# Warm-up products from a tile of zeros: twelve of them and not eight, and six more behind the first incidence product

## The chip, the cores and the metric

One Trainium2 chip, 8 cores, all running the same program, each on its own share of the graphs (8 pairs of graphs a core). The metric is the device time of the slowest core in microseconds (us), which holds the span from the first to the last instruction and a little around it. No data passes between the cores; a core that is late alone sets the time.

## What is computed

128 graphs of 128 nodes with 256 features go through four graph layers, each followed by a residual sum and a layer norm. Cut to what matters:

```python
x = layernorm(x + relu(concat(x, adj @ x / deg) @ W.T))          # layer 0
x = layernorm(x + softmax(w) * (x @ Wv))                         # layer 1, w from q.(adj @ k)
# layer 2: H = (adj != 0), Be = 1/H.sum(1), Dn = 1/(H @ w)
#   conv(x) = Dn * (H @ (Be * (H.T @ (x @ W)))) + b, twice with relu and norm between
x = layernorm(x + conv2(norm(relu(conv1(x)))) + x)
x = layernorm(x + relu(sum of three hops of x over a softmax-like transition))   # layer 3
```

## The kernel before, in words

Each core works in pairs of graphs (0 to 7). Matmuls on numbers of full width are made from three products of rounded halves, `hi*hi + hi*lo + lo*hi` (function `three`, lines 806 to 808). The order of every engine's work is written out by hand: `PE_ORDER`, `DVE_ORDER`, `ACT_ORDER`, `POOL_ORDER` and `SP_ORDER` (SP issues all DMAs). A word such as `mixer:0@0` in `PE_ORDER` is task, pair and PSUM bank. An engine takes its tasks strictly in that order and waits on semaphores for their inputs.

The stretch that the change touches is the start. GpSimd (POOL) sets constants: the memset of `ident` (L636), others (L637 to L647), and an affine select that makes `ident` the identity (L649). TensorE (PE) waits for eleven of these steps, then does 8 warm-up products of `ident` by `ident` into bank 0, whose results nobody reads (L791). Each stands in the trace as two records. Behind them in PE's order come:

- `mixer:0` (L958), the first incidence product H.T·H/Be of both graphs of pair 0. It needs `adjT_in`, the scaled incidence that VectorE (DVE, L1442, L1448) and ScalarE (ACT, L1213, L1215) make of it.
- `neighbors:0`, the first of the three-part products (L806 to L808). It needs the split weights `split_wb:0` and the split `xT` of pair 0.

ACT's order there is `round_adjT:0 scale_inc:0 round_first_b:0 round_first_a:0 copy_mixer:0 round_mixer:0 round_wb:0 round_wa:0`. So the rounding of the weights (L1097) stands behind the copy of the mixer product (L1222) and its rounding (L1172), and needs the weights' DMA (`units_middle<-in_w`, L610; SP's third DMA). DVE then splits the weights (L1320), and PE starts `neighbors:0`.

From there on PE goes through `PE_ORDER` to the last products `zero_a:7` and `zero_b:7`; what follows them is a short tail on DVE, ACT and POOL and the last stores. `take` (called by each PE task) waits until the earlier user of the same bank has been read.

Of the kernel before, what the change touches and what calls it, by code (L numbers as in the profile page):

```python
# [12 lines left out]
P = 128  # L13
PAIR = 2
GROUP = 2

WARM_UPS = 8
BANKS = 8


SLOTS = dict(xT_in=4, adjT_in=4, adj_in=4, x_in=2, masks_in=2, adj_c=2, y_out=4)

PE_ORDER = """
    mixer:0@0 neighbors:0@1 self:0@2 aggregate:0@3 neighbors:1@4 neighbors:2@5 neighbors:3@6 aggregate:1@7 aggregate:2@0
    self:1@1 self:2@3 self:3@2 aggregate:3@4 mixer:1@5 mixer:2@6 mixer:3@7 neighbors:4@1 neighbors:5@0 neighbors:6@3
    aggregate:4@5 make_g:0@6 neighbors:7@1 flip_x1:0@7 aggregate:5@0 mixer:4@3 self:4@4 self:5@2 aggregate:6@5 mixer:5@6
    keys:0@1 flip_x1:1@7 make_scores:0@3 weigh:0@4 mixer:6@6 mixer:7@1 keys:1@3 flip_x1:2@7 self:6@4 self:7@6 weigh:1@0
# [149 lines left out]
    neighbors="split_xwb", self="add_x1", aggregate="scale_agg", flip_x1="split_x1T", keys="copy_keys", weigh="reduce_w",  # L177
# [90 lines left out]
def count(task, pair):  # L268

    if task in GROUPED:  # L270
        return pair // GROUP + 1
    return RANK[task, 0 if task in ONCE and (task, pair) not in RANK else pair]


def in_order(order):

    return [(word.split(":")[0], Turn(int(word.split(":")[1].split("@")[0]))) for word in order.split()]


def run(order, tasks):  # L280
    for task, t in in_order(order):
        tasks[task](t)


def plan(order):

    place, before, last = {}, {}, {}
    for word in order.split():
        if "@" in word:
            turn, number = word.split("@")  # L290
            user = turn.split(":")[0], int(turn.split(":")[1])
            place[user] = int(number)
            before[user] = last.get(place[user])
            last[place[user]] = user
    return place, before
# [14 lines left out]

def graph_layers(nc, nodes, nodes_t, w0, wqk, wv1, w1, w2, wk, wk_two, wv3, vectors_in, b1, b2, ab, bk, out):
    PAIRS, _, _ = nodes.shape
    N = P
    FC = wv1.shape[1]
# [9 lines left out]
    with ctx:  # L324
        def sb(name, shape, dt=F32):
            return ctx.enter_context(nc.sbuf_tensor(name, [P] + shape, dt))

        def sem(name):
            return ctx.enter_context(nc.semaphore(name))

        banks = [ctx.enter_context(nc.psum_tensor(f"bank{i}", [P, 512], F32)) for i in range(BANKS)]
        BANK, BEFORE = plan(PE_ORDER)
# [12 lines left out]
        ident, mean_ones = sb("ident", [P]), sb("mean_ones", [P])  # L345
        b1_all, b2_all, beta_all = sb("b1_all", [H]), sb("b2_all", [F]), sb("beta_all", [F])
        score_bias, bias_all = sb("score_bias", [2]), sb("bias_all", [F])
        minus_half, minus_one, eps_col, ab_all = sb("minus_half", [PAIR]), sb("minus_one", [PAIR]), sb("eps_col", [PAIR]), sb("ab_all", [1])
        eps_degree = sb("eps_degree", [PAIR])
        GAMMA, BETA, BV, AW, MASK = 0, HC, 2 * HC, 2 * HC + FC, 2 * HC + 3 * FC  # L350
# [4 lines left out]
        def slots(name, shape):  # L355
# [13 lines left out]
        PLANS = {size: plan(order) for size, order in UNIT_ORDER.items()}  # L369
        units = {size: sb(f"units_{size}", [1 + max(place.values()), WIDTH[size]], UNIT_DT[size])  # L370
                 for size, (place, _) in PLANS.items()}
        SIZE = {name: size for size, names in READERS.items() for name in names}

        def unit(name, shape, at=0):

            size, dims = SIZE[name], "abcd"[:len(shape)]
            length = 1
            for extent in shape:
                length *= extent

            def of_turn(t):
                whole = units[size][:, PLANS[size][0][name, t.pair], at:at + length]
                return whole.rearrange(f"p ({' '.join(dims)}) -> p {' '.join(dims)}", **dict(zip(dims, shape)))
            return of_turn
# [19 lines left out]
        mixer = unit("mixer", [PAIR, N])  # L404
# [62 lines left out]
        together = {name: sem(name) for name in TOGETHER}  # L467
        S = {task: together[SHARED[task]] if task in SHARED else sem(f"{task}_done") for task in TASKS}
        LOADED = {task: sem(f"{task}_done") for task, _ in in_order(SP_ORDER) if task in ONCE}
        zeroed = sem("zeroed")  # L470
        sent, fetched = ({name: [sem(f"{name}_{what}{i}") for i in range(2)] for name in BY_BLOCKS if BY_BLOCKS[name]} for what in ("sent", "fetched"))
        scratch = {name: nc.dram_tensor(f"{name}_turned", [max(1, len(pairs)), P, PAIR, FC, 4, 32], F32, kind="Internal").ap()
                   for name, pairs in BY_BLOCKS.items()}
# [43 lines left out]
        def of(buffer, t):  # L517
            return buffer(t)
# [4 lines left out]
        def bank_of(task, t):  # L523
            return banks[BANK[task, t.pair]]
# [108 lines left out]

        @block.gpsimd
        def _(pool):
            pool.memset(ident[:, :], 0.0).then_inc(zeroed, 1)  # L636
            pool.memset(minus_half[:], -0.5).then_inc(zeroed, 1)  # L637
            pool.memset(minus_one[:], -1.0).then_inc(zeroed, 1)
# [146 lines left out]
        @block.tensor  # L785
        def _(pe):

            pe.wait_ge(zeroed, 11)

            for _ in range(WARM_UPS):  # L790
                pe.matmul(banks[0][:, 0:P], ident[:, :], ident[:, :], start=True, stop=True)  # L791

            def wait_split(name, t):
                task = f"lower_{name}T" if t.pair in BY_BLOCKS[name] else f"split_{name}T"
# [1 line left out]

            def take(t, task):

                if BEFORE[task, t.pair]:
                    user, pair = BEFORE[task, t.pair]  # L800
                    pe.wait_ge(S[BANK_READ[user]], count(BANK_READ[user], pair))
                return bank_of(task, t)

            def three(dst, rows, columns, start, stop):

                pe.matmul(dst, rows[0], columns[0], start=start, stop=False)  # L806
                pe.matmul(dst, rows[0], columns[1], start=False, stop=False)  # L807
                return pe.matmul(dst, rows[1], columns[0], start=False, stop=stop)  # L808
# [21 lines left out]
            def make_g(t):  # L830

                bank = take(t, "make_g")
                pe.wait_ge(LOADED["load_g"], 16 * 2)
                for r in range(FC):
                    for c in range(FC):
                        last = pe.matmul(halves(bank)[:, r], wqT_in[:, c, r * P:(r + 1) * P], wkT_in[:, c, :],  # L836
                                         start=c == 0, stop=c == FC - 1)
                last.then_inc(S["make_g"], 1)

            def make_mean(t):  # L840

                bank = take(t, "make_mean")
                pe.wait_ge(S["weigh_w2"], count("weigh_w2", 0))
                for half, rows in enumerate((gamma_w2, beta_w2)):
                    last = pe.matmul(halves(bank)[:, half], mean_ones[:], rows[:], start=True, stop=True)
                last.then_inc(S["make_mean"], 1)
# [124 lines left out]
            def hidden_graph(b, task):  # L971
                def go(t):
                    bank = take(t, task)
                    pe.wait_ge(S["split_w1"], count("split_w1", 0))
                    pe.wait_ge(S["split_zT"], t.done())
                    for c in range(FC):
                        last = three(bank[:, :], (of(zT_hi, t)[:, c, b], of(zT_lo, t)[:, c, b]),
                                     (w1_hi[:, c, :], w1_lo[:, c, :]), c == 0, c == FC - 1)
                    last.then_inc(S[task], 1)
                return go  # L980
# [92 lines left out]
            def zero_graph(b, task):  # L1073
                def go(t):
                    bank = take(t, task)[:, 0:F]
                    pe.wait_ge(S["lower_hop"], t.done())
                    three(bank, (of(edgesT_hi, t)[:, b], of(edgesT_lo, t)[:, b]), (of(hop_hi, t)[:, b], of(hop_lo, t)[:, b]),
                          True, True).then_inc(S[task], 1)
                return go

            run(PE_ORDER, dict({"self": self_product}, zero_a=zero_graph(0, "zero_a"), zero_b=zero_graph(1, "zero_b"), make_g=make_g, make_mean=make_mean, make_scores=make_scores,
                neighbors=neighbors, aggregate=aggregate,
                flip_x1=flip_x1, keys=keys, weigh=weigh, spread=spread, gather_w=gather_w, values=values,
                mixer=mixer_product, mix=mix, hidden_a=hidden_graph(0, "hidden_a"), hidden_b=hidden_graph(1, "hidden_b"),
# [563 lines left out]
```

## Time and profile before

| | us |
|---|---|
| time, median of 3 runs (lowest, highest) | 210.47 (210.45, 210.73) |
| the profiled execution's own time | 210.57 |
| its span on the slowest core (core 7) | 208.8 |
| spans of the eight cores | 206.5 to 208.8 |
| PE busy on the slowest core | 195.8 (94%) |

The trace is one execution; it can be read on each of the eight cores. Times in it count from the core's first instruction. A timeline row gives start, duration, engine, source line, operation, output and inputs and a count, and in brackets how long the engine had been idle and what ended that. Matmuls are pipelined: their durations overlap, and the distance from one start to the next tells the rate. For a product of 256 columns that distance is 0.21 us at TensorE's lower clock of 1.2 GHz and 0.12 us at its higher one of 2.4 GHz.

### The profile page before, as it was taken

To read this page: it belongs to the slowest core of one execution; us is meant where nothing else is said; L and a number is where in the kernel's file an instruction comes from. 1 tells how busy PE (TensorE), PEld (TensorE's weight loads), DVE (VectorE), ACT (ScalarE), POOL (GpSimd) and SP (SyncE) were. 2 spreads that over 40 slices of the span, in tenths; PEclk is the share of its full clock that TensorE was granted. 3 is DMA by queue.
4 is the path that set the end of the run, shared out by engine and by line. 5 is a ranking of instruction groups with operands and counts; after the bars stand their busy time and mean duration, and the time that the engine had idled before them with its cause. 6 is when DMAs were issued, how large, how long until landed. Compare 5 with 4: busy or idle time off the path is not lost.

```text
span 208.8 us, 4768 instructions; the slowest of 8 cores (206.5 to 208.8 us)
## 1 busy us (share of the span) xinstructions
PE 195.8 (94%) x1505; PEld 188.9 (90%) x1505; DVE 160.4 (77%) x527; ACT 146.5 (70%) x322; POOL 146.8 (70%) x259
## 2 busy tenths in 40 slices
PE   4599999999999999999999999999999999999940
PEld 4599999999999988999899889999999999999930
DVE  1527467887558599985899789986599995998994
ACT  5438989999992798755883984385339977757522
POOL 5268999999999989169584930287957494765783
PEclk9999999999999999999999999999999999999995
DMA  4899984768200000000000000001000023011004
GB/s 129 235 284 291 240 212 109 214 138 245 81 25 5 0 2 3 0 0 3 2 2 3 0 0 0 5 0 39 16 0 3 0 82 99 27 55 50 23 27 151
DMA packets 10260, 14.61 MB, mean 70 GB/s; under 512 B 1398, under 2 KB 5884, under 8 KB 10236
## 3 DMA queue, kind: packets, MB, share of 16 engines
q1 hardware_dynamic: 10236, 14.31, 24.2%
q8 instruction: 12, 0.20, 0.4%
q14 instruction: 12, 0.10, 0.2%
HBM read 12.21 MB, written 2.10 MB: 69 GB/s over the span
## 4 chain that ended last, share of the span: by engine, by line
PE 91%; DVE 5%; POOL 1%; issue 1%; ACT 1%; POOLq 0%
PE bank L806 24%; PE bank L808 23%; PE bank L807 23%; PE bank L927 4%; PE bank L968 3%; PE bank L826 3%; PE bank L987 3%; PE bank L958 2%; PE bank L791 2%; PE bank L1037 1%; PE bank L836 1%; DVE y_out L1536 1%; DVE stats L1373 1%; DVE y_out L1546 0%; DVE y_out L1553 0%
## 5 line engine op out<-in xcount | busy, mean ns | idle before, releaser
L806 PE MATMUL bank<-w_hi,units_split 128*128 128x256 f32 (+1 forms) x160 | 51.5, 322 | 2.3 <-DVE w_lo L1320 2.3
L808 PE MATMUL bank<-w_hi,units_split 128*128 128x256 f32 (+1 forms) x160 | 49.8, 311 | 0.0
L807 PE MATMUL bank<-w_lo,units_split 128*128 128x256 f32 (+1 forms) x160 | 49.7, 311 | 0.0
L806 PEld LDWEIGHTS bank<-w_hi,units_split 128*128 128x128 f32 x160 | 31.3, 196 | 3.6 <-DVE w_lo L1320 2.6
L808 PEld LDWEIGHTS bank<-w_hi,units_split 128*128 128x128 f32 x160 | 31.2, 195 | 1.5
L807 PEld LDWEIGHTS bank<-w_lo,units_split 128*128 128x128 f32 x160 | 31.3, 196 | 1.0
L737 POOL TENSOR_TENSOR rstd<-variance_eps,minus_half 128x2 f32<-128x2 f32 x39 | 27.3, 700 | 3.1
L1148 ACT ACTIVATE units_middle<-units_middle,offset,rstd 128x256 f32<-128x256 f32 x48 | 26.0, 594 | 3.2 <-POOL offset L740 3.0
L1358 DVE TENSOR_TENSOR units_split<-bank,units_split 128x512 fp32r<-128x512 f32 x32 | 21.7, 684 | 7.1 <-ACT units_split L1138 6.7
L1373 DVE BATCH_NORM_STATS2 stats<-units_middle 128x6 f32<-128x256 f32 x48 | 17.4, 410 | 2.7 <-POOL units_middle L761 2.7
L806 PE MATMUL bank<-wk_hi,units_split 128*128 128x256 f32 x64 | 18.4, 288 | 0.0
L807 PE MATMUL bank<-wk_lo,units_split 128*128 128x256 f32 x64 | 18.0, 282 | 0.0
L808 PE MATMUL bank<-wk_hi,units_split 128*128 128x256 f32 x64 | 18.0, 281 | 0.0
L1172 ACT ACTIVATE units_split<-units_middle 128x512 fp32r<-128x512 f32 x16 | 10.1, 631 | 7.9 <-DVE units_middle L1485 5.6
L713 POOL TENSOR_TENSOR units_split<-units_middle,units_split 128x512 fp32r<-128x512 f32 x8 | 10.4, 1304 | 7.3 <-ACT units_split L1172 7.2
L691 POOL TENSOR_TENSOR units_split_half<-units_narrow,units_split_half 128x256 fp32r<-128x256 f32 x8 | 5.9, 738 | 13.1 <-ACT units_split_half L1172 13.1
L806 PE MATMUL bank<-units_split,units_split_half 128*128 128x256 f32 x48 | 14.3, 299 | 0.2 <-POOL units_split L713 0.2
L767 POOL TENSOR_TENSOR units_middle<-units_middle,b_all 128x512 f32<-128x512 f32 x8 | 10.2, 1289 | 5.8 <-ACT units_middle L1228 5.8
L735 POOL TENSOR_TENSOR mean_minus<-moments,minus_one 128x2 f32<-128x2 f32 x31 | 6.5, 211 | 10.7 <-DVE moments L1381 10.5
L1138 ACT ACTIVATE units_split<-bank 128x512 fp32r<-128x512 f32 x16 | 9.5, 597 | 6.4 <-PE bank L968 3.8
L808 PE MATMUL bank<-units_split,units_split_half 128*128 128x256 f32 x48 | 13.7, 285 | 0.0
L807 PE MATMUL bank<-units_split,units_split_half 128*128 128x256 f32 x48 | 13.7, 284 | 0.0
(177 smaller groups left out, 668.2 us busy)
## 6 DMA issues: line engine op xcount, KB each, us to landing
xT_in<-in_nodes_t SPq DMA_DIRECT2D x8, 256.0 KB, 7.0
x_in<-in_nodes SPq DMA_DIRECT2D x8, 256.0 KB, 4.1
out<-y_out SPq DMA_DIRECT2D x7, 256.0 KB, 2.0
adjT_in<-in_nodes_t SPq DMA_DIRECT2D x8, 128.0 KB, 6.7
adj_in<-in_nodes_t SPq DMA_DIRECT2D x8, 128.0 KB, 6.7
masks_in<-in_nodes SPq DMA_DIRECT2D x8, 128.0 KB, 5.8
adj_c<-in_nodes_t SPq DMA_DIRECT2D x8, 128.0 KB, 3.5
units_wide<-in_w SPq DMA_DIRECT2D x2, 512.0 KB, 4.4
```

Source lines behind the costliest of these rows:

```text
L713: pool.tensor_tensor(flat(of(hop_lo, t)), flat(of(hop_whole, t)), flat(of(hop_hi, t)).bitcast(F32), ALU.subtract)\
L737: last = pool.tensor_tensor(rstd[:, norm, t.pair], variance_eps[:, norm, t.pair], minus_half[:], ALU.pow)
L767: pool.tensor_tensor(of(x2_twice, t), of(x2_twice, t), b2_all[:].unsqueeze(1).broadcast_to([P, PAIR, F]), ALU.add)\
L806: pe.matmul(dst, rows[0], columns[0], start=start, stop=False)
L807: pe.matmul(dst, rows[0], columns[1], start=False, stop=False)
L808: return pe.matmul(dst, rows[1], columns[0], start=False, stop=stop)
L927: last = pe.matmul(bank[:, b * N:(b + 1) * N], of(keysT, t)[:, c, b], whole[:, c, b], start=c == 0, stop=c == FC - 1)
L1138: act.activation(as_row(of(dst, t)), bank_of(source, t)[:, 0:width], ACT.Copy)\
L1148: last = act.activation(x, x, ACT.Identity, bias=offset[:, norm, t.pair, b:b + 1], scale=rstd[:, norm, t.pair, b:b + 1])
L1172: act.activation(flat(of(hi, t)), flat(of(full, t)), ACT.Copy).then_inc(S[task], 1)
L1358: dve.tensor_tensor(as_row(of(lo, t)), bank_of(source, t)[:, 0:width], as_row(of(hi, t)).bitcast(F32), ALU.subtract)\
L1373: last = dve.bn_stats(stats[:, norm, t.pair, b], of(NORMED[norm], t)[:, b])
```

## The change

Three edits. A tile `warm` of 128x128 zeros is set by a memset that is now POOL's first of the program's own; the warm-up products read it and wait for it alone, and there are 12. PE's wait for the other constants now stands behind the warm-ups. A new PE task `keep_warm:0@1`, 6 products of `warm` by `warm` into bank 1, stands between `mixer:0` and `neighbors:0`; `neighbors:0`, which uses the same bank, doesn't wait for it beyond PE's own order.

```diff
-WARM_UPS = 8
+WARM_UPS = 12
+KEEP_WARM = (6,)
@@ PE_ORDER
-    mixer:0@0 neighbors:0@1 self:0@2 aggregate:0@3 ...
+    mixer:0@0 keep_warm:0@1 neighbors:0@1 self:0@2 aggregate:0@3 ...
@@
+        warm = sb("warm", [P])
-        zeroed = sem("zeroed")
+        zeroed, warm_zeroed = sem("zeroed"), sem("warm_zeroed")
@@ gpsimd
+            pool.memset(warm[:], 0.0).then_inc(warm_zeroed, 1)
             pool.memset(ident[:, :], 0.0).then_inc(zeroed, 1)
@@ tensor
+            pe.wait_ge(warm_zeroed, 1)
+            for _ in range(WARM_UPS):
+                pe.matmul(banks[0][:, 0:P], warm[:], warm[:], start=True, stop=True)
             pe.wait_ge(zeroed, 11)
-            for _ in range(WARM_UPS):
-                pe.matmul(banks[0][:, 0:P], ident[:, :], ident[:, :], start=True, stop=True)
+            def keep_warm(t):
+                for _ in range(KEEP_WARM[t.pair]):
+                    pe.matmul(bank_of("keep_warm", t)[:, 0:P], warm[:], warm[:], start=True, stop=True)
@@ take
-                if BEFORE[task, t.pair]:
+                if BEFORE[task, t.pair] and BEFORE[task, t.pair][0] != "keep_warm":
@@
-            run(PE_ORDER, dict({"self": self_product}, ...
+            run(PE_ORDER, dict({"keep_warm": keep_warm, "self": self_product}, ...
```

## Rows read from the trace of the kernel before

**Rows 1.** The page of core 7, chain that ended last: share by engine.
```profile
PE 91%; DVE 5%; POOL 1%; issue 1%; ACT 1%; POOLq 0%
```

**Rows 2.** The list of cores: span and mean granted clock.
```profile
core 0: 207.8 us, clock 0.977
...
core 3: 206.5 us, clock 0.990
...
core 6: 208.1 us, clock 0.983
core 7: 208.8 us, clock 0.987
```

**Rows 3.** Timeline of core 7, its start: start us, us, engine, line, operation.
```profile
0.72 1.28 ACT L1131 ACT_TABLE_LOAD   x1 [0.72 <-PEq L1641]
0.72 0.20 POOL L636 MEMSET ident<- 128x128 f32 x1 [0.29 <-POOLq L1641]
...
0.86 0.10 POOL L637 MEMSET minus_half<- 128x2 f32 x1
...
2.34 0.29 POOL L649 TENSOR_SCALAR_AFFINE_SELECT ident<-ident 128x128 f32<-128x128 f32 x1 [0.25 <-POOL bias_pick L647]
...
2.69 3.79 PE L791 MATMUL bank<-ident 128*128 128x128 f32 x16 [2.69 <-POOL ident L649]
...
3.59 0.72 POOL L685 TENSOR_TENSOR units_split_half<-adjT_in,units_split_half 128x256 fp32r<-128x256 f32 x1 [0.73 <-ACT units_split_half L1131]
...
4.03 0.68 ACT L1215 ACTIVATE units_inc<-units_narrow,edge_inv 128x128 f32<-128x128 f32 x2
...
6.27 1.07 PE L958 MATMUL bank<-units_inc,units_narrow 128*128 128x129 f32 x4
...
7.37 0.39 ACT L1222 ACTIVATE units_narrow<-bank 128x256 f32<-128x256 f32 x1 [2.04 <-PE bank L958]
...
8.11 1.13 ACT L1097 ACTIVATE w_hi<-units_middle 128x512 fp32r<-128x512 f32 x2
```

**Rows 4.** Timeline of core 7, PE alone: the first three-part products, and where their distance falls.
```profile
9.61 0.58 PE L806 MATMUL bank<-w_hi,units_split 128*128 128x256 f32 x1 [2.27 <-DVE w_lo L1320]
...
15.32 0.41 PE L808 MATMUL bank<-units_split,units_split_half 128*128 128x256 f32 x1
15.53 0.32 PE L806 MATMUL bank<-units_split,units_split_half 128*128 128x256 f32 x1
15.69 0.28 PE L807 MATMUL bank<-units_split,units_split_half 128*128 128x256 f32 x1
```

**Rows 5.** Timeline of core 0, PE alone: first product, and both changes of distance.
```profile
9.60 0.39 PE L806 MATMUL bank<-w_hi,units_split 128*128 128x256 f32 x1 [2.27 <-DVE w_lo L1320]
...
10.66 0.42 PE L808 MATMUL bank<-w_hi,units_split 128*128 128x256 f32 x1
10.88 0.42 PE L806 MATMUL bank<-w_hi,units_split 128*128 128x256 f32 x1
...
14.07 0.28 PE L806 MATMUL bank<-units_split,units_split_half 128*128 128x256 f32 x1
```

**Rows 6.** Timeline of core 3, PE alone: first product, and the next two.
```profile
9.61 0.38 PE L806 MATMUL bank<-w_hi,units_split 128*128 128x256 f32 x1 [2.28 <-DVE w_lo L1320]
9.83 0.28 PE L807 MATMUL bank<-w_lo,units_split 128*128 128x256 f32 x1
9.95 0.29 PE L808 MATMUL bank<-w_hi,units_split 128*128 128x256 f32 x1
```

**Rows 7.** Timeline of core 2, PE alone: warm-ups and first incidence product.
```profile
2.69 3.43 PE L791 MATMUL bank<-ident 128*128 128x128 f32 x16 [2.69 <-POOL ident L649]
5.95 0.61 PE L958 MATMUL bank<-units_inc,units_narrow 128*128 128x129 f32 x4
```

**Rows 8.** Timeline of core 6, PE and ACT: first product, rounding of its weights.
```profile
8.62 0.63 ACT L1097 ACTIVATE w_hi<-units_middle 128x512 fp32r<-128x512 f32 x1 [0.74 <-DMA units_middle<-in_w]
...
10.03 0.58 PE L806 MATMUL bank<-w_hi,units_split 128*128 128x256 f32 x1 [3.01 <-DVE w_lo L1320]
```

**Rows 9.** Tile of the first weights, cores 7, 0, 6: issue at 1.63 to landing.
```profile
DMA to landing us min/median/max: 3.6/3.6/3.6
...
DMA to landing us min/median/max: 5.6/5.6/5.6
...
DMA to landing us min/median/max: 7.0/7.0/7.0
```

**Rows 10.** The chain in order of time, core 7: transposes, eight records of 128 columns.
```profile
45.12 1.00 PE bank L927 x8
46.12 0.90 PE bank L958 x8
```

More of the change, by code:

```diff
@@ L23 @@
 PE_ORDER = """
-    mixer:0@0 neighbors:0@1 self:0@2 aggregate:0@3 neighbors:1@4 neighbors:2@5 neighbors:3@6 aggregate:1@7 aggregate:2@0
+    mixer:0@0 keep_warm:0@1 neighbors:0@1 self:0@2 aggregate:0@3 neighbors:1@4 neighbors:2@5 neighbors:3@6 aggregate:1@7 aggregate:2@0
     self:1@1 self:2@3 self:3@2 aggregate:3@4 mixer:1@5 mixer:2@6 mixer:3@7 neighbors:4@1 neighbors:5@0 neighbors:6@3
@@ L1079, in zero_graph @@
                 return go
-            run(PE_ORDER, dict({"self": self_product}, zero_a=zero_graph(0, "zero_a"), zero_b=zero_graph(1, "zero_b"), make_g=make_g, make_mean=make_mean, make_scores=make_scores,
+            run(PE_ORDER, dict({"keep_warm": keep_warm, "self": self_product}, zero_a=zero_graph(0, "zero_a"), zero_b=zero_graph(1, "zero_b"), make_g=make_g, make_mean=make_mean, make_scores=make_scores,
                 neighbors=neighbors, aggregate=aggregate,
```

## The prediction

> **What bounds the kernel now.** Read first the page's chain that ended last: PE holds 91% of it [rows 1], and from 9.6 us on it hardly pauses. So the end moves with two things alone: when the first three-part product starts, and how long PE then runs at the lower clock. Next the list of cores: same program, yet 206.5 to 208.8 us, and the slowest alone is the time [rows 2]. The timelines of PE's start, core by core, show why.
>
> - Core 3 starts `neighbors:0` at 9.61 and stands 0.12 us from product to product at once, 2.4 GHz [rows 6]. It ends at 206.5.
> - Core 0 starts at 9.60 fast, goes to 0.21 us a product (1.2 GHz) at 10.66 and back at 14.07 [rows 5]. It ends at 207.8: this slow stretch costs 207.8 - 206.5 = 1.3 us. Four further cores show such a stretch (1, 2, 4, 5), core 2 from its first product on.
> - Core 7 starts at 9.61 and is slow until 15.5 [rows 4]. It costs 208.8 - 206.5 = 2.3 us. Its clock never rose in the warm-ups.
> - Core 6 starts 0.42 later, at 10.03, since its weights land late (ACT waited 0.74 for them, [rows 8]), and is slow for 3.3 us: 208.1.
>
> What ends last before `neighbors:0` is the chain mixer end, copy, rounding, rounding of the weights, split: 7.34, 7.37, 8.11, 9.61 [rows 3, 4], 2.27 us after the mixer; or the weights' landing plus 1.41 (8.62 to 10.03, [rows 8]). The landings lie 3.6 to 7.0 us behind an issue at 1.63, so at 5.2 to 8.6; four of eight are at 5.6 or more [rows 9].
>
> **When the clock rises and falls.** Rises seen: core 2's sixteen records take 3.43 and not 3.79 us and its mixer 0.61 and not 1.07 [rows 7, 3], so it rose at some 5.6, 2.9 us after PE's start at 2.69. The longest that unbroken work went on slowly is core 7's: 9.61 to 15.53, 5.9 us [rows 4]; its 2.69 to 7.34 (4.65 us) didn't do. Falls seen: after an idle gap of 2.27 (core 0) to 3.01 us (core 6), but not after the same gap on core 3 [rows 5, 8, 6].
> The Trainium skill ("TensorE: Matmul & The Clock Gate", Part 1) says that the moment of the rise isn't tied to the kernel's start and differs from run to run of one kernel. By that the eight cores are eight draws, and the time is the worst of them; the eight traces agree: warm-ups at 2.69 on all, rises from 5.6 to 15.5. Its section "Why this matters for your kernels" has the clock fall only after gaps longer than any here, by which the fallen case below would drop out and 208.7 be all but certain; core 0's fall after 2.27 us is against it, and the measurement decides.
>
> **The change part by part.**
>
> *Start of the warm-ups.* The memset of `warm` takes the place of `ident`'s at 0.72 and lasts 0.20. PE started 0.06 behind the affine select's end (2.34 + 0.29 = 2.63, then 2.69), so now at 0.72 + 0.20 + 0.06 = 0.98: 1.71 earlier. The other memsets move by the 0.14 from L636's start to L637's, and end some 0.6 before POOL's next work at 3.59 [rows 3]: nothing. That PE is ready at 0.98 no row shows directly; ACT at 0.72 was released by PE's own sequencer, so I take 0.98 and keep 2.69 as the other end.
>
> *Four more products.* Slowly, eight took 2.69 to 6.27 = 3.58 [rows 3]; 16 records, so 0.22 each. Twelve take 3.58 + 8 x 0.22 = 5.34, to 6.32, against 6.27 now. On a core whose clock is slow throughout, `mixer:0` moves by +0.05, and with it what follows. The operands are ready at 4.71 (4.03 + 0.68), up to 5.75 on the core with the latest `adjT`. The wait for the constants behind them costs nothing: done by 2.8.
>
> *Unbroken work.* From 0.98 through mixer (4 records, 0.9) and keep-warms (12 records, 12 x 0.21 = 2.5 slow) PE works until 6.32 + 0.85 + 2.5 = 9.7 if it stays slow. That is 8.7 us, more than the 5.9 of the longest wait for a rise. So every core rises between 0.98 + 2.9 = 3.9 and 0.98 + 5.9 = 6.9, ahead of its first three-part product. No core repeats core 7: 2.3 us are gone there.
>
> *What the six cost.* A fast record of 128 columns is 0.11 us (0.90/8, [rows 10]; nearest row for a product of full width). Rise at 6.9: (6.9 - 1.1)/0.21 = 27 of 40 records are done, 13 x 0.11 later it is 8.3. Rise at 3.9: 13 done, 27 x 0.11 = 3.0, end 6.9 (the mixer at some 5.6). `neighbors:0` is queued behind them, but can't start before mixer end + 2.27, that is 9.2 in the late case and 7.9 in the early one. So they cost nothing, hidden by ACT's and DVE's chain. Without that cover (clock still slow) they end at 9.7 to 9.8 and push `neighbors:0` by 0.2.
>
> *The earlier mixer.* Where the clock rises before 6.3 the mixer ends 0.6 to 1.7 earlier and `neighbors:0` follows as far as the weights are there (core 5 does so already, 9.00). It helps cores with early weights, which won't be the slowest.
>
> *Sum.* The slowest core is now the one with the latest weights. As core 6: first product 10.03, no slow stretch: core 3's 206.5 + (10.03 - 9.61) = 206.9. From core 6's side: 208.1 - 1.3 = 206.8. I take 206.9. The profiled execution has 210.57 - 208.8 = 1.77 us outside the span, so 206.9 + 1.8 = 208.7. It was 0.10 above the median of the runs shown; that I leave inside the rounding. Gain 1.8 us, 0.9%.
>
> **Rivals.**
>
> *A core still falls.* Idle between keep-warms and `neighbors:0` is 9.2 - 8.3 = 0.9 us for a late rise, but for an early rise with late weights 9.2 - 6.9 = 2.3 (landing 7.8 and 1.41) or 10.03 - 6.9 = 3.1: as long as the gaps after which cores fell. Price 1.3 us on that core. With first product at 9.2 it is 206.1 + 1.3 = 207.4, 209.2 as a time; at 9.6 it is 209.6, and on the core with the latest weights 208.1 + 1.8 = 209.9. Against it: it wants both on one core; half of the cores have early weights and start at 7.9 to 8.8. For it: one of eight is enough.
>
> *Weights land early on all cores.* Then the slowest is a core of late rise, mixer end 7.0, first product 9.2: 206.1 to 206.5, time 208.1. Against: seen once in eight is a landing 0.7 behind the next.
>
> *Warm-ups start late or the slow core stays.* If PE isn't ready until near 2.69 and rises only around 8.6, the mixer ends at some 8.6, the first product is at 10.9, and 206.5 + 1.3 = 207.8, time 209.6. If besides it falls or rises late, some 210.3: no change.
>
> *Slower: zeros don't raise the clock.* If products of nothing but zeros counted for less than `ident`'s, PE would be slow through all eighteen, `neighbors:0` at 9.8, and any core could then wait core 7's 5.9 us. The core with late weights does it from 10.03: 208.8 + 0.42 = 209.2, time 211.0. It decides as soon as the rise doesn't come before the first product on the latest core. Against it: `ident` is zero in 127 of 128 places and raised the clock on core 2 in the midst of the warm-ups [rows 7].
>
> **How the numbers follow.** Forecast 208.7: 0.47. A core falls (209.2 to 209.9): 0.33. Early weights (208.1): 0.10. Late start or no change (209.6 to 210.3): 0.07. Slower (211.0): 0.03. This kernel's measurement tells 0.2% (0.42 us) from no change. Faster: 0.47 + 0.33 + 0.10 less 0.02 from the top of the falls = 0.88; same 0.09; slower 0.03. The range must hold the forecast, the early weights and nearly all of the falls: 208.0 to 210.0.
>
> **What would show it.** Warm-ups: 24 records from 0.98. On every core `neighbors:0`'s products 0.12 us apart from the start; the slowest core is one whose ACT row L1097 waits for the DMA; all spans within 206.9. A core with rows 0.21 us apart for 3.4 us behind 10 us shows the fall. The forecast is wrong if the first warm-up is much later than 1.0, if a core starts `neighbors:0` slowly, or if PE shows new waits at 12 to 20 us on cores that start at 8 us.

## The result, and the profile after

The changed kernel takes 208.38 us (median of 6 runs, 208.19 to 210.01), beside 210.83 us (210.45 to 211.11) for the kernel before in the same number of runs: a ratio of 0.9897, 95% interval 0.9865 to 0.9929. That is 1% faster, by 2.4 us; 208.7 and a gain of 1.8 us were forecast. Five of the six runs lie within 0.24 us. The sixth is at 210.01, with core 0 at 208.2 and all others at 207.2 or less; core 0's mean granted clock was 0.978 in it, that of every other core in the six runs 0.985 to 0.993. Ratios and ranges in this document leave out executions of 227 to 235 us, in which cores of one die had a mean granted clock of 0.81 to 0.85 over the whole run.

The list of cores, profiled execution of the changed kernel (208.38 us): all eight now end within 0.5 us, where they were 2.3 apart [rows 2].

```profile
core 0: 206.2 us, clock 0.987
core 1: 206.5 us, clock 0.988
core 2: 206.1 us, clock 0.990
...
core 4: 206.6 us, clock 0.990
core 5: 206.1 us, clock 0.985
core 6: 206.6 us, clock 0.986
core 7: 206.3 us, clock 0.988
```

The timeline of PE on core 7, which lost most before [rows 3, 4]. L796 are the warm-ups, L970 the mixer product, L803 the keep-warms, L818 to L820 the three-part products (L806 to L808 before).

```profile
0.98 5.49 PE L796 MATMUL bank<-warm 128*128 128x128 f32 x24 [0.98 <-POOL warm L640]
6.26 0.94 PE L970 MATMUL bank<-units_inc,units_narrow 128*128 128x129 f32 x4
7.04 1.50 PE L803 MATMUL bank<-warm 128*128 128x128 f32 x12
9.48 0.39 PE L818 MATMUL bank<-w_hi,units_split 128*128 128x256 f32 x1 [0.94 <-DVE w_lo L1332]
9.70 0.28 PE L819 MATMUL bank<-w_lo,units_split 128*128 128x256 f32 x1
9.82 0.28 PE L820 MATMUL bank<-w_hi,units_split 128*128 128x256 f32 x1
```

The warm-ups begin at 0.98 and their 24 records are slow throughout (5.49 us). The mixer product's four records take 0.94 and not 1.07, so the clock rose in them, and the twelve of the keep-warms are fast (1.50 us). The idle time ahead of the first three-part product is 0.94 and not 2.27 us, and the products behind it are 0.12 us apart at once, where core 7 had gone on at 0.21 until 15.5.

Two cores share the last place, for different reasons. Core 6, its ACT timeline and then the first product on PE:

```profile
6.89 0.72 ACT L1137 ACTIVATE units_split<-xT_in 128x256 fp32r<-128x256 f32 x2 [1.60 <-DMA xT_in<-in_nodes_t]
7.52 0.36 ACT L1234 ACTIVATE units_narrow<-bank 128x256 f32<-128x256 f32 x1
...
8.24 1.13 ACT L1109 ACTIVATE w_hi<-units_middle 128x512 fp32r<-128x512 f32 x2
```

```profile
9.74 0.38 PE L818 MATMUL bank<-w_hi,units_split 128*128 128x256 f32 x1 [1.45 <-DVE w_lo L1332]
```

Its mixer was over at 6.95, but ACT stood at the rounding of `xT` of pair 0, which comes ahead of the mixer's copy in its order, until that DMA landed. Core 4 had an early start, first product at 8.36. The timeline of PE and then of DVE, core 4:

```profile
8.36 0.39 PE L818 MATMUL bank<-w_hi,units_split 128*128 128x256 f32 x1 [0.94 <-DVE w_lo L1332]
...
23.27 1.50 PE L970 MATMUL bank<-units_inc,units_narrow 128*128 128x129 f32 x12
25.44 0.36 PE L818 MATMUL bank<-w_hi,units_split 128*128 128x256 f32 x1 [0.67 <-POOL units_split L686]
```

```profile
20.17 0.80 DVE L1399 TENSOR_REDUCE degree<-adj_in 128x2 f32<-128x256 f32 x2 [2.68 <-DMA adj_in<-in_nodes_t]
```

DVE waited 2.68 us for `adj` of pairs 1 and 2, issued at 10.5 and landed 9.4 to 9.6 us later; POOL's splits of `xT` (L686) stand behind work that needs those degrees, and PE waited for them. That wait doesn't stand among PE's of the other seven cores. The same place on core 6:

```profile
24.47 1.50 PE L970 MATMUL bank<-units_inc,units_narrow 128*128 128x129 f32 x12
25.73 0.36 PE L818 MATMUL bank<-w_hi,units_split 128*128 128x256 f32 x1
```

Core 4 was 1.38 us ahead of core 6 at the first product, 1.20 at these mixer products, and 0.29 behind them.

### The profile page after: what moved, and what is told of

The parts are those of the page before. It is cut to its first block, busy times and chain, and to the rows that moved or that the text cites. A ratio compares the mean times of both kernels' runs of the same rounds, so it can differ in the third digit from the quotient of the medians.

```text
span 206.6 us, 4810 instructions; the slowest of 8 cores (206.1 to 206.6 us)
## 1 busy us (share of the span) xinstructions
PE 195.9 (95%) x1525; PEld 188.6 (91%) x1525; DVE 160.4 (78%) x527; ACT 146.4 (71%) x322; POOL 146.9 (71%) x260
## 4 chain that ended last, share of the span: by engine, by line
PE 81%; DMA 5%; DVE 5%; SPq 4%; POOL 2%; issue 1%; POOLq 0%
PE bank L818 22%; PE bank L819 21%; PE bank L820 21%; DMA adj_in<-in_nodes_t 5%; PE bank L939 4%; PE bank L980 3%; PE bank L838 3%; PE bank L999 3%; SPq L614 2%; SPq L562 1%; PE bank L970 1%; PE bank L1049 1%; PE bank L848 1%; SPq L558 1%; POOL units_middle L766 1%
## 5 line engine op out<-in xcount | busy, mean ns | idle before, releaser
L818 PE MATMUL bank<-w_hi,units_split 128*128 128x256 f32 (+1 forms) x160 | 50.3, 314 | 1.6 <-DVE w_lo L1332 0.9
L819 PE MATMUL bank<-w_lo,units_split 128*128 128x256 f32 (+1 forms) x160 | 48.7, 305 | 0.0
L820 PE MATMUL bank<-w_hi,units_split 128*128 128x256 f32 (+1 forms) x160 | 48.7, 304 | 0.0
L818 PEld LDWEIGHTS bank<-w_hi,units_split 128*128 128x128 f32 x160 | 30.2, 189 | 3.0 <-DVE w_lo L1332 1.1
L820 PEld LDWEIGHTS bank<-w_hi,units_split 128*128 128x128 f32 x160 | 30.1, 188 | 1.4
L819 PEld LDWEIGHTS bank<-w_lo,units_split 128*128 128x128 f32 x160 | 30.2, 188 | 1.0
L818 PE MATMUL bank<-wk_hi,units_split 128*128 128x256 f32 x64 | 18.4, 288 | 0.0
L820 PE MATMUL bank<-wk_hi,units_split 128*128 128x256 f32 x64 | 18.0, 282 | 0.0
L818 PE MATMUL bank<-units_split,units_split_half 128*128 128x256 f32 x48 | 14.4, 300 | 0.2 <-POOL units_split L718 0.2
L820 PE MATMUL bank<-units_split,units_split_half 128*128 128x256 f32 x48 | 13.5, 282 | 0.0
L1488 DVE SCALAR_TENSOR_TENSOR units_wide<-bank,dn_col,b_all 128x512 f32<-128x512 f32 x16 | 11.6, 742 | 1.7 <-PE bank L820 1.6
```

Of the source, the lines that this page charges most:

```text
L1488: dve.scalar_tensor_tensor(of(hidden, t)[:, b], bank_of(product, t)[:, :], dn_col[:, t.pair, b:b + 1], b1_all[:], ALU.mult, ALU.add).then_ ...
```

## The experiments

Kernels of one group ran on one chip, beside runs of the kernel before on it. Chips differ (the medians of before are 210.81, 211.62 and 212.60), so only ratios are compared between groups, and a small difference of ratios between two chips is weaker evidence than one within a group.

### First group: which part does it, and do zeros matter (before: 210.81)

**Warm-ups alone.** The twelve from zeros at 0.98, without keep-warms.

```diff
-    mixer:0@0 keep_warm:0@1 neighbors:0@1 ...
+    mixer:0@0 neighbors:0@1 ...
```

> The twelve warm-ups from zeros at 0.98 us, no keep-warms behind the incidence product. Theory (the clock rises early on every core, but the idle gap ahead of the first three-part product lets it fall again; the keep-warms close that gap): the gap is 2.3 to 3 us again, several cores show about 3.4 us of products 0.21 us apart from about 10 us on at 1.3 us each, slowest span 207.8 to 208.3, time 209.7 to 210.3, a ratio to before of 0.995 to 1.0. Rival (the early rise and the earlier mixer are what counts, the keep-warms are idle ornament): as the changed kernel, 208.2 to 208.8, no slow products.

Measured: ratio 0.9982 (0.9960 to 1.0005), 210.55 us; the runs spread from 209.49 to 211.29. This is the theory's ratio, and no gain clear of noise. PE on core 4, where the clock rose at the end of the warm-ups and fell again behind an idle gap of 2.27 us:

```profile
6.08 0.61 PE L970 MATMUL bank<-units_inc,units_narrow 128*128 128x129 f32 x4
8.96 0.39 PE L818 MATMUL bank<-w_hi,units_split 128*128 128x256 f32 x1 [2.27 <-DVE w_lo L1332]
...
9.52 0.41 PE L818 MATMUL bank<-w_hi,units_split 128*128 128x256 f32 x1
...
12.71 0.28 PE L818 MATMUL bank<-w_hi,units_split 128*128 128x256 f32 x1
```

Cores 0, 6 and 7 fell as well, core 7 before its first product. Cores 1, 2, 3 and 5 didn't, and core 3 had the longest gap of all:

```profile
0.98 4.35 PE L796 MATMUL bank<-warm 128*128 128x128 f32 x24 [0.98 <-POOL warm L640]
...
9.09 0.39 PE L818 MATMUL bank<-w_hi,units_split 128*128 128x256 f32 x1 [3.14 <-DVE w_lo L1332]
...
11.95 0.28 PE L820 MATMUL bank<-w_hi,units_split 128*128 128x256 f32 x1
```

So an early start gives every core its rise (the latest at some 7.2) and hardly any time: the gap gives it back. And the length of the gap alone doesn't tell who falls. Over all the traces of this case twelve cores fell, behind gaps of 1.92 to 3.01 us; six with gaps of 2.23 to 3.14 us did not; of the cores with a gap under 1.8 us none did.

**Keep-warms alone.** The eight warm-ups of the identity at 2.69, and six keep-warms of the identity.

```diff
-    mixer:0@0 neighbors:0@1 ...
+    mixer:0@0 keep_warm:0@1 neighbors:0@1 ...
+KEEP_WARM = (6,)
```

> The kernel before with its eight warm-ups of the identity at 2.69 us, and six keep-warms (of the identity as well) behind the first incidence product. Theory: unbroken work goes from 2.69 to 9.6 us even if it is slow, 6.9 us, more than the 5.9 us of the longest slow stretch seen, so every core rises by 8.6 us and the gap left is under 1.5 us; mixer as late as before. Slowest span 206.5 to 207.0, time 208.2 to 208.8: nearly the whole gain. Rival (the early start is what counts): cores rise as late as before and the time is 210 to 210.8.

Measured: ratio 0.9921 (0.9904 to 0.9939), 209.23 us, spans 206.1 to 206.8. PE on core 5, where the clock rose in the keep-warms (1.95 us and not 1.50):

```profile
6.27 1.07 PE L964 MATMUL bank<-units_inc,units_narrow 128*128 128x129 f32 x4
7.13 1.95 PE L797 MATMUL bank<-ident 128*128 128x128 f32 x12
9.61 0.38 PE L812 MATMUL bank<-w_hi,units_split 128*128 128x256 f32 x1 [0.54 <-DVE w_lo L1326]
```

All eight cores were fast from the first product on; on five of them (3 to 7) the clock rose only in the keep-warms. So these do two things: they keep PE at work until the clock rises, and they shorten the gap behind it. The keep-warms alone give 0.8%, the whole change 1.0%, and the intervals of the two overlap; the time is 0.4 us over the theory's upper end. Whether the earlier start adds the rest, by first products at 8.1 to 9.7 where they are at 9.0 to 9.6 here, is not shown.

**Ones for zeros.**

```diff
-            pool.memset(warm[:], 0.0).then_inc(warm_zeroed, 1)
+            pool.memset(warm[:], 1.0).then_inc(warm_zeroed, 1)
```

> The changed kernel with the warm tile set to 1.0 and not to 0. Theory (what TensorE multiplies doesn't matter to the clock here): the same as the changed kernel, 208.2 to 208.8, ratio 0.99, the warm-up rows fall from 0.22 to 0.11 us apart at moments spread from 4 to 7 us as with zeros. Rival (zeros count for less, the rise comes later with them): rises and mixer earlier with ones on all cores by half a us or more and no fallen core in any run.

Measured: ratio 0.9901 (0.9881 to 0.9921), 208.77 us. The warm-ups last 4.40 to 5.49 us on the eight cores, with zeros in the changed kernel 4.38 to 5.49. Core 2, with ones:

```profile
0.98 4.40 PE L796 MATMUL bank<-warm 128*128 128x128 f32 x24 [0.98 <-POOL warm L640]
```

No difference between ones and zeros shows, in the time or in when the clock rises.

**Twelve keep-warms.** `KEEP_WARM = (12,)`.

> The changed kernel with 12 keep-warms and not 6. The one run of it at 210.01 us had a core at 208.2 us. Theory (that core rose early, had its inputs late, and fell in the gap): 12 more records of 0.11 us close the gap by 1.3 us; on a core that rises late they end at 9.7 us against a first product at 9.2 to 9.5, so cost up to 0.4 us there. No run above 209.3, median 208.4 to 208.8. Rival (the slow run has another cause): a run of about 210 still turns up, or the median rises by over 0.5 us since the keep-warms stand in front of the first product.

Measured: ratio 0.9902 (0.9885 to 0.9920), 208.74 us, runs 208.32 to 208.99; no run near 210, though five runs can't exclude a rare one. PE on core 7:

```profile
7.03 2.84 PE L803 MATMUL bank<-warm 128*128 128x128 f32 x24
9.63 0.37 PE L818 MATMUL bank<-w_hi,units_split 128*128 128x256 f32 x1
```

No idle is left on this core, and the first product is at 9.63 where core 7 of the changed kernel, equally late in its rise, had 9.48: 0.15 us for a closed gap. Cores 3 and 5 kept gaps of 0.77 and 0.51. The slowest core, core 0 with 207.2, waited on PE for 0.4 us later, for the DMA of `in_wqk`.

### Second group: the bounds of what is left (before: 211.62)

**The changed kernel again.**

> The changed kernel itself, on the chip and beside the runs of the three that follow. Theory and rival agree: a ratio to before near 0.99 (208.2 to 208.9), now and then a run near 209.5 to 210 when a core with late inputs falls.

Measured: ratio 0.9901 (0.9884 to 0.9919), runs 209.39 to 209.70. The same gain in a second place. In its trace cores 0 to 3 end 1.0 to 2.1 us behind the others; the last section shows their clock.

**No warm-ups at all.** `WARM_UPS = 0`, no keep-warms.

> No warm-ups and no keep-warms at all. Theory (what is gained is clock alone, worth about 1.3 us for 3.4 us of slow products and 2.3 for 6): the mixer runs at its operands, some 4.8 us, neighbors:0 starts at 7.9 to 10 as inputs allow, slowly, for 3.5 to 6.5 us. Early cores gain up to 1.7 us by the start and lose up to 2.7 by the clock; the core with late inputs starts at 9.5 to 10 and is slow for up to 6: span 208.0 to 209.2, time 209.8 to 211.0, about the kernel before. Rival (warm-ups are worth more than their delay of the mixer, the clock stays low long): 212 or more.

Measured: ratio 0.9973 (0.9957 to 0.9989), runs 210.47 to 211.80: faster than the kernel before. PE on core 1, the slowest:

```profile
5.26 1.20 PE L970 MATMUL bank<-units_inc,units_narrow 128*128 128x129 f32 x4 [5.26 <-ACT units_inc L1227]
10.09 0.58 PE L818 MATMUL bank<-w_hi,units_split 128*128 128x256 f32 x1 [3.63 <-DVE w_lo L1332]
...
13.46 0.37 PE L818 MATMUL bank<-w_hi,units_split 128*128 128x256 f32 x1
13.66 0.28 PE L819 MATMUL bank<-w_lo,units_split 128*128 128x256 f32 x1
```

The mixer runs at its operands and so 1 us earlier, other cores start `neighbors:0` at 8.3 to 9.4, and all are slow until 12.3 to 14.5. The time is as the theory has it. The eight warm-ups of before bought a clock that most cores lost again, and paid for it with a later mixer: on this chip a loss of 0.6 us.

**Weights first.** ACT rounds and DVE splits the first weights ahead of the mixer's copy.

```diff
-    ... round_first_a:0 copy_mixer:0 round_mixer:0 round_wb:0 ...
+    ... round_first_a:0 round_wb:0 copy_mixer:0 round_mixer:0 ...
-    ... split_first_a:0 make_dn:0 split_wb:0 ...
+    ... split_first_a:0 split_wb:0 make_dn:0 ...
```

> The changed kernel with ACT's rounding of the first weights, and DVE's splitting of them, moved ahead of the copy and rounding of the mixer product, so neighbors:0 no longer waits 2.27 us behind the mixer. Theory (from here the inputs bound the start: xT and weights landing, and later adj, landing 8 to 9.6 us behind its issue): neighbors:0 starts up to 0.8 us earlier on cores whose inputs are there, but the slowest core, whose inputs are late, gains 0 to 0.3, and early cores meet the wait for adj's degrees near 20 to 25 us: time 208.1 to 208.8, within 0.3 us of the changed kernel. Rival (the chain behind the mixer is the bound on every core): 0.6 to 0.8 us less, 207.5 to 207.8.

Measured: ratio 0.9873 (0.9851 to 0.9894), runs 208.66 to 209.35, all below those of the changed kernel on that chip (209.39 to 209.70), in the mean 0.5 us. First products at 7.2 to 9.3. PE on core 6, and what PE waited for later:

```profile
6.65 1.50 PE L803 MATMUL bank<-warm 128*128 128x128 f32 x12
7.91 0.36 PE L818 MATMUL bank<-w_hi,units_split 128*128 128x256 f32 x1
```

```profile
PE bank L818 <- DVE units_split L1370: 0.8, 1, 0.8
PE bank L818 <- DVE w_lo L1328: 0.5, 1, 0.5
```

It starts 1.8 us ahead of the 9.74 of the changed kernel's latest core and gives 1.3 of it back in two waits. The slowest cores, 0 and 1 with 207.5, start at 9.02 and 9.34 behind idle gaps of 0.70 and 1.39, with their inputs late. The gain lies between what the two theories said: the chain behind the mixer bounded some cores and the inputs others.

**`adj` ahead of `wv`.** SP's loads of `adj` for pairs 1 and 2 before `load_wv:0 load_two:0`.

> The changed kernel with SP's loads of adj for pairs 1 and 2 issued ahead of those of wv and of the two weights. Theory (cores that start early lose their lead waiting for the degrees of adj, as core 4 did with 0.9 us at 25 us): adj lands 2 to 3 us earlier, that wait goes, and the slowest core is one that started late, 206.4 or so: 0.1 to 0.4 us less than the changed kernel. Rival (the wait on adj hits no core that sets the time, or wv becomes the next late transfer): no change within 0.1 us, or a PE wait on wv_lo near 30 to 40 us and 0.3 us or more slower.

Measured: ratio 0.9928 (0.9900 to 0.9956), runs 209.31 to 211.03, three of six over 210.4; neither the theory's gain of 0.1 to 0.4 us nor a loss clear of noise. Its profiled execution (209.48) caught a fall. PE on core 6:

```profile
0.98 4.39 PE L796 MATMUL bank<-warm 128*128 128x128 f32 x24 [0.98 <-POOL warm L640]
5.70 0.69 PE L970 MATMUL bank<-units_inc,units_narrow 128*128 128x129 f32 x4 [0.33 <-ACT units_inc L1227]
...
9.64 0.39 PE L818 MATMUL bank<-w_hi,units_split 128*128 128x256 f32 x1 [1.92 <-DVE w_lo L1332]
...
11.20 0.42 PE L820 MATMUL bank<-w_hi,units_split 128*128 128x256 f32 x1
...
14.36 0.28 PE L820 MATMUL bank<-units_split,units_split_half 128*128 128x256 f32 x1
```

An early rise (4.39 us for the warm-ups and not 5.49), late inputs, a gap of 1.92, and a slow stretch from 11 to 14.3: the forecast's case of a fallen core, caught in the kernel with six keep-warms. Whether the loads' order hurts as well the fourth kernel below asks.

### Third group: combinations (before: 212.60)

**Eight warm-ups, six keep-warms.** `WARM_UPS = 8`, the rest as changed.

> The changed kernel with 8 warm-ups and not 12. Theory (the unbroken work is what must be long enough; the warm-ups beyond the mixer's operands only delay the mixer): on cores whose clock is still slow the mixer starts at some 4.8 us and not 6.3, the keep-warms end at 6.7 to 8.3, the first product is where inputs allow, 8 to 9.6; but with late inputs the gap is 2 to 3 us again, so falls turn up in a part of the runs: median 0.2 to 0.8 us above the changed kernel's ratio of 0.990, ratio 0.991 to 0.994, runs spread by over 1 us. Rival (the earlier mixer is worth more): ratio 0.986 to 0.989.

Measured: ratio 0.9883 (0.9866 to 0.9901), from three runs of 209.79 to 210.38. A fourth took 212.98 and is not in the ratio: core 3 alone needed 211.1 us, at a mean granted clock of 0.983, the highest of its eight, and there is no trace of it. By the ratio the rival is right: the theory's 0.991 to 0.994 lies outside. Eight warm-ups look no worse than twelve, but the kernel with twelve didn't run on this chip, and three runs are few. The mechanism of the theory is there: core 7 fell (rise in the warm-ups, first product at 9.94, a gap of 2.62, slow from 11.1 to 14.3), and was the slowest at 208.0. Core 1 shows something else:

```profile
5.46 0.68 PE L970 MATMUL bank<-units_inc,units_narrow 128*128 128x129 f32 x4 [0.70 <-ACT units_inc L1227]
```

Its warm-ups were slow to their end (3.78 us), its mixer fast (0.68 us): the clock rose although PE had just been idle for 0.70 us.

**Weights first, twelve keep-warms.**

> The order with the weights first, and 12 keep-warms. Theory (inputs bound the first product, keep-warms only cover the gap): no core falls; on cores that rise at 7 us the keep-warms end at 9.5 and hold the first product back by 0.5 us against six of them: ratio 0.987 to 0.990, runs within 0.6 us of each other. Rival (falls still cost the version with six): ratio 0.985 to 0.987.

Measured: ratio 0.9879 (0.9862 to 0.9896), runs 209.71 to 210.51. No gap and no fall on any core; first products at 8.3 to 9.6, those of the late risers held back by the keep-warms. The ratio is the theory's, the runs spread by 0.8 and not 0.6; against six keep-warms in that order (0.9873, on another chip) no gain shows.

**Weights first, eight warm-ups, twelve keep-warms.**

> The order with the weights first, 8 warm-ups and 12 keep-warms: the mixer at its operands, 4.8 us and later, work unbroken until some 8 us. Theory (both the start at the inputs and the covered gap): first product 7.7 to 9.2 us on all cores, none falls save where inputs come after 9.5: ratio 0.984 to 0.988, the best of all. Rival (the start is not the bound any more, adj and the rounding behind it are): no better than with the weights first alone, 0.987 to 0.989, with PE waits of 0.5 us or more between 10 and 26 us.

Measured: ratio 0.9894 (0.9871 to 0.9917), runs 209.57 to 211.09. The theory's ratio is missed, the rival's (up to 0.989) lies in the interval, but its reason isn't what held the slowest core. PE and one row of DVE on core 5, the slowest with 209.3:

```profile
0.98 3.79 PE L796 MATMUL bank<-warm 128*128 128x128 f32 x16 [0.98 <-POOL warm L640]
5.54 1.20 PE L970 MATMUL bank<-units_inc,units_narrow 128*128 128x129 f32 x4 [0.77 <-ACT units_inc L1227]
6.53 4.40 PE L803 MATMUL bank<-warm 128*128 128x128 f32 x24
...
8.87 0.69 DVE L1332 TENSOR_TENSOR w_lo<-units_middle,w_hi 128x512 fp32r<-128x512 f32 x1 [1.21 <-ACT w_hi L1109]
...
10.69 0.36 PE L818 MATMUL bank<-w_hi,units_split 128*128 128x256 f32 x1
```

Eight warm-ups are over before the mixer's operands are there. Here PE was idle for 0.77 us, the rise came late in the keep-warms (4.40 us; slow throughout they would be 5.1, fast 2.8), and PE went through all of them while the inputs waited: the split weights were there at 9.56, the first product is at 10.69. Core 7, idle for 0.63, was the same (4.31 us, first product at 10.45). So keep-warms do cost time where the clock stays slow, some 1.1 us here.

**`adj` ahead of `wv`, twelve keep-warms.**

> The order with adj loaded ahead of wv, and 12 keep-warms. With six, three of six runs were at 210.5 to 211.0 and its profile had one core fall. Theory (those three runs are falls, of chance and not of the loads' order): no run over 0.7 us above the fastest, ratio 0.989 to 0.991. Rival (adj ahead of wv makes late weights the bound): the runs spread as before and the ratio stays 0.992 to 0.995.

Measured: ratio 0.9886 (0.9871 to 0.9902), four runs of 210.05 to 210.42. With the gap nearly closed (at most 1.09 us, on core 6) no core fell and the spread is gone. That speaks for falls in the three runs over 210.4 of that order with six, and doesn't show them: they have no trace, and the one fall that was caught stands in a run of 209.48. Late rises can spread the runs without any fall, too, as the 1.5 us of the kernel above show, whose trace has none. The order of these loads made nothing faster than the others.

## Why the prediction was right, and where it was not

- **Start of the warm-ups at 0.98**: measured to the digit on all cores. On a core that has not risen the mixer begins behind the twelve at 6.26 (6.32 forecast).
- **Every core rises by 6.9**: the latest did within the mixer, begun at 6.26; in other traces of kernels with twelve warm-ups the latest rose at some 7.2, a little past the bound. That it takes unbroken work, as the sum supposes, is not shown. For it: two cores with an idle PE of 0.63 and 0.77 us rose only at some 9.6, late in their keep-warms. Against it: core 1 of the kernel with eight warm-ups and six keep-warms rose across an idle 0.70 us, and cores 0, 1, 3 and 4 of the kernel before were slow to the end of their mixer (1.07 us) and fast at the first product, with 2.27 us of idle between.
- **The six cost nothing**: they end fast, and an idle 0.94 us or more is left behind them on all eight cores. The uncovered case, estimated at 0.2 us for six, was met only in another kernel: with twelve behind eight warm-ups it was some 1.1 us.
- **The slowest core starts with late inputs, 206.9**: measured 206.6, first product at 9.74 and not 10.03. Core 3's 206.5 before, plus 9.74 less 9.61, is 206.6: the sum holds with the true start in it. But the step named the wrong gate, the weights' landing. It was `xT` of pair 0, whose rounding stands ahead of the mixer's copy on ACT, that held core 6. ACT waited for it on five of the eight cores (0, 1, 3, 5, 6), and on three of them (3, 5, 6) the gap was longer for it than the 0.94 us of the chain behind the mixer. The first weights held nobody: on cores 2 and 4 ACT waited for the second tile of them, behind the first product's. That a core late by another input came out 0.3 us from the forecast is in part luck.
- **"It helps cores with early weights, which won't be the slowest"**: this step failed. Core 4 started at 8.36 and tied for the last place. Of its lead of 1.38 us over core 6, 0.91 was lost at the one wait behind `adj` (1.20 ahead of it, 0.29 behind), the rest in smaller parts that no row shows singly. The forecast's time survived, since both reasons end near 206.6. Nor did half of the cores start at 7.9 to 8.8: only cores 2 and 4 did (8.13, 8.36), the others at 9.09 to 9.74.
- **A core still falls**: the run at 210.01 fits its 209.9. It has no trace, but the granted clock of its slowest core, 0.978, is that of the fallen cores 0, 1 and 4 of the kernel before (0.977 and 0.978). The two falls caught with six keep-warms (cores of the kernels with `adj` ahead and with eight warm-ups) were an early rise with late inputs, as said. That a gap is as long as those after which cores fell doesn't decide it alone: a gap of 3.14 us left one core up, 1.92 brought one down. The rule of the Trainium skill that was weighed ahead ("TensorE: Matmul & The Clock Gate", "Why this matters for your kernels") warns of gaps of more than some 3 us. The 3.01 us of core 6 before lies at that limit, but eleven of the twelve falls came after 1.92 to 2.79 us, and here the measurement decides against it.
- **Zeros don't raise the clock**: out, by the ones.
- What the forecast didn't see in the kernel before: it spoke of 1.3 to 2.3 us lost by a slow stretch, and the kernel without warm-ups shows that its eight warm-ups were a loss on balance.

## What to carry to other kernels

Warm-ups are worth what is still fast when the real work starts: carry them through every wait until the operands of the first long product are there, and look at the idle gap ahead of it before adding warm-ups at the front. In a program on eight cores look at all of them; the clock's rise comes at another moment on each, and the worst draw is the time. More of them isn't better: twelve keep-warms closed the gap for 0.15 us on a core whose clock had risen, and cost some 1.1 us on one where it had not. When the clock is settled, the next bound is the order in which the first inputs land and are rounded: moving the weights' rounding ahead gave another 0.5 us.

## What the hardware showed that was not expected

On the second and third chip the cores of a die had a third granted level, 0.81, under full load. The stretches of the changed kernel, second group, core 0 and then core 4 (columns: PE, PEld, DVE, ACT, POOL busy with counts, granted clock, DMA share, GB/s):

```profile
9.00:17.00 8.00, 8.00 (x66) 7.82 (x67) 5.24 (x23) 6.17 (x15) 7.08 (x8) 1.00 0.93 274
18.00:28.00 10.00, 10.00 (x78) 10.00 (x77) 5.26 (x18) 8.35 (x24) 9.14 (x13) 0.81 0.93 263
30.00:100.00 70.00, 70.00 (x545) 66.62 (x544) 54.20 (x199) 57.36 (x127) 57.99 (x94) 1.00 0.25 63
```

```profile
18.00:28.00 10.00, 10.00 (x86) 10.00 (x86) 5.60 (x19) 9.40 (x27) 9.44 (x13) 1.00 0.90 261
```

In the same 10 us core 0 did 78 products and core 4 did 86. Cores 0 to 3 ended at 207.1 to 207.6, cores 4 to 7 at 205.5 to 206.1. On the third chip both dies had it, in three of the four traces on all eight cores; in that of eight warm-ups and six keep-warms cores 6 and 7 never had it while 4 and 5, of the same die, did from about 18.5 to 33.6 us of their own time. In the traces of before, of the changed kernel and of the first group no core had it. The Trainium skill ("TensorE: Matmul & The Clock Gate", Part 1) tells of a level of 13/16 for a whole die when three or more of its cores run dense products, held while the load lasts. The level agrees, and so does the die in the trace above. Against it stand cores 6 and 7 of the other trace, that the level went after some 10 us though PE stayed busy, and that the same kernel's trace of the first section shows none of it. It may be a part of the differences between chips, which isn't shown, as the kernel before has no trace on the second and third; the ratios are each taken on one chip.
